# Five groups of 2, 4, 4, 4 and 2 tiles in place of four groups of 4 in a transformer block

**Profiler page.** The page is one execution under the profiler, slowest core; times in us unless marked ns, Lnnn a source line. Parts: engine busy times, 40 slices in busy tenths (PEclk is TensorE's granted clock), DMA queues, the critical chain, the costliest instruction groups (busy, mean ns, idle before and its releaser), DMA issues.

```text
span 281.6 us, 7119 instructions
## 1 busy us (share of the span) xinstructions
PE 263.8 (94%) x3016; PEld 223.8 (79%) x3016; DVE 185.7 (66%) x286; ACT 157.0 (56%) x313; POOL 98.7 (35%) x96
## 2 busy tenths in 40 slices
PE   7996698879998979999999999999999999999995
PEld 7886586757866758889878788989787789988885
DVE  5832525874789967856478968654799865556653
ACT  4326544536856867553657877455566773145540
POOL 1247632621192464240326551602324642040000
PEclk9999658999999999999999999999999999999999
DMA  6241522000010000010200000100000000100002
GB/s 246 100 151 51 174 77 79 5 2 2 0 50 27 2 3 0 2 38 22 66 30 2 0 2 2 37 0 21 22 0 3 2 0 5 54 21 0 0 0 77
DMA packets 6655, 9.70 MB, mean 34 GB/s; under 512 B 992, under 2 KB 5344, under 8 KB 6624
## 3 DMA queue, kind: packets, MB, share of 16 engines
q1 hardware_dynamic: 6336, 8.70, 9.6%
q10 hardware_dynamic: 288, 0.56, 0.5%
HBM read 7.15 MB, written 2.10 MB: 33 GB/s over the span
## 4 chain that ended last, share of the span: by engine, by line
PE 59%; ACT 3%; issue 2%; DVE 2%; POOL 2%; ACTq 0%; DVEq 0%; POOLq 0%
PE ps_m L283 21%; PE ps_m L559 12%; PE ps_a L283 8%; PE ps_c L507 3%; PE ps_a L473 3%; PE ps_c L283 2%; PE ps_a L559 2%; PE ps_c L559 2%; PE ps_c L487 2%; PE ps_a L455 2%; PE ps_c L496 1%; PE ps_c L515 1%; PE ps_a L335 1%; ACT w_raw L811 1%; POOL s_sb L974 1%
## 5 line engine op out<-in xcount | busy, mean ns | idle before, releaser
L283 PE MATMUL ps_m<-h_hi,w_hi 128*128 128x512 f32 x116 | 49.6, 428 | 1.5 <-ACT gate L837 1.5
L283 PE MATMUL ps_m<-h_lo,w_hi 128*128 128x512 f32 x116 | 45.6, 393 | 0.0
L283 PE MATMUL ps_m<-h_hi,w_lo 128*128 128x512 f32 x116 | 45.5, 392 | 0.0
L843 ACT ACTIVATE g_hi<-gate 128x512 fp32r<-128x512 f32 x32 | 20.3, 634 | 37.5 <-DVE gate L1299 37.5
L974 POOL TENSOR_TENSOR s_sb<-s_sb,s_max 128x1024 f32<-128x1024 f32 x12 | 22.9, 1911 | 30.1 <-DVE s_max L1250 30.1
L1291 DVE SCALAR_TENSOR_TENSOR gate<-ps_m,vec,gate 128x512 f32<-128x512 f32 x28 | 20.9, 746 | 14.1 <-PE ps_m L283 11.5
L994 POOL TENSOR_TENSOR g_lo<-gate,g_hi 128x512 fp32r<-128x512 f32 x12 | 15.6, 1297 | 35.1 <-ACT g_hi L843 35.1
L559 PE MATMUL ps_m<-w_hi,g_hi 128*128 128x256 f32 x96 | 27.8, 289 | 0.0
L283 PEld LDWEIGHTS ps_m<-h_hi,w_hi 128*128 128x128 f32 x116 | 21.8, 188 | 7.3 <-ACT gate L837 1.9
L559 PE MATMUL ps_m<-w_lo,g_hi 128*128 128x256 f32 x96 | 27.0, 281 | 0.0
L559 PE MATMUL ps_m<-w_hi,g_lo 128*128 128x256 f32 x96 | 26.9, 281 | 0.0
(11 more groups left out here) (160 smaller groups left out, 639.0 us busy)
## 6 DMA issues: line engine op xcount, KB each, us to landing
w_raw<-weights SPq DMA_DIRECT2D x7, 512.0 KB, 4.3
x_in<-x SPq DMA_DIRECT2D x4, 512.0 KB, 4.0
out<-y SPq DMA_DIRECT2D x16, 128.0 KB, 1.8
s_sb<-mod_w ACTq DMA_DIRECT2D x1, 512.0 KB, 5.0
w_raw<-weights SPq DMA_DIRECT2D x1, 256.0 KB, 6.0
w_pr<-proj_w SPq DMA_DIRECT2D x1, 256.0 KB, 4.1
proj_b<-rows SPq DMA_DIRECT2D x1, 128.0 KB, 5.9
mlp_b<-rows SPq DMA_DIRECT2D x1, 128.0 KB, 4.5
```

Source lines behind the costliest of these rows:

```text
L283: last = pe.matmul(dst, lhs[a][:, k, lhs_at], rhs[b][:, k, rhs_at], start=(k == 0 and (a, b) == PARTS[0]), stop=(k == n - 1 and (a, b) == ...
L843: act.activation(g_hi[:, j, :], gate[:, j % 2, :], ACT.Copy).then_inc(g_hi_done, 1)
```

**Old kernel.**

| what | value |
|---|---|
| time, median of 3 runs (lowest to highest) | 284.88 us (283.55 to 285.68) |
| profiled execution: its time, its span | 283.36 us, 281.6 us |
| PE, DVE, ACT, POOL busy | 263.8, 185.7, 157.0, 98.7 us |
| `PEclk` in the 40 slices of 7 us | 9999658999..., then 9 to the end |
| PE in the chain that ended last | 59% of the span |
| PE idle between two instructions, by releaser, 0 to 75 us | 3.1 us (`o_t`, 4 times), 2.4 (`by_head`), 2.4 (`m_t`), 1.5 (`ident`), 1.2 (`x`) |
| the same, 73 to 282 us | 1.5, 0.8, 0.7 and 0.2 us, once each |

**Task.**

```python
# x (32, 64, 256), cond (32, 256), mask (32, 64); 16 heads of 16
def adaln(x, c, ...):
    sc = silu(c)
    shift = sc @ shift_w.T + shift_b
    scale = clip(sc @ scale_w.T + scale_b + 1.0, 0.1, 10.0)
    norm = maximum(norm2(x, axis=-1) * 256 ** -0.5, 1e-6)
    return x / norm * norm_w * scale[:, None, :] + shift[:, None, :]

x = x + attention(adaln(x, c), mask, qkv_w, proj_w, proj_b)   # masked softmax per head
h1, h2 = split(adaln(x, c) @ w1.T + b1, 2)                    # 2 x 1024
x = x + (silu(h1) * h2) @ w2.T + b2
```

**Change tried.** The group sizes become a table; loops, slices and semaphore counts go by it. The first and the last group have two tiles. Weight chunks are loaded to four buffers (two of them are `gate` and `y`, not yet in use) in place of two. x of group 0 goes to a part of `x1`, so that x of group 1 can be loaded at once into `x_in`. One mask copy is loaded early, and mask table and exponent table are made before the first keys, where 19 `keep_warm` products stood (8 stay); the two `keep_warm` calls inside `first_group` go. Group 1's transposes, K and Q stand between the two tiles of group 0's attention. Copies of the first K and V and one weight split go to VectorE. `last_stage` interleaves the two tiles' attention of the last group with the MLP of the group before.

```diff
-TILES = 4
-GROUPS = BATCH * SEQ // GTOK
+GROUP_TILES = (2, 4, 4, 4, 2)
+GROUPS = len(GROUP_TILES)
+FIRST = tuple(sum(GROUP_TILES[:g]) for g in range(GROUPS + 1))
+TILES = max(GROUP_TILES)
...
+        x_first = x1[:, 2:2 + GROUP_TILES[0], :]
+        raw_bufs = [w_raw[:, 0], w_raw[:, 1], gate[:].rearrange("p i n -> p (i n)"), y[:].rearrange("p t c -> p (t c)")]
...
             def load_w(s):
-                if s >= 2:
-                    wait_w_lo(sp, s - 2)
+                if s >= 4:
+                    wait_w_lo(sp, s - 4)
...
             load_x(0)
+            load_w(0)
             sp.dma_start(vec[:], vecs).then_inc(vec_loaded, 16)
-            load_w(0)
+            sp.dma_start(mask_raw[row_tile(0), :], mask).then_inc(mask_first_loaded, 16)
             load_w(1)
+            load_w(2)
+            load_x(1)
+            load_w(3)
...
@@ first_group on TensorE
                 first_scores(0)
-                v_proj(0, (2, 3))
-                exp_table()
                 first_scores(1)
                 max_transposed(0)
-                mask_table(0)
+                x_transposed(1, ps_m)
+                max_transposed(1)
                 scores_t(0)
-                keep_warm(4)
-                first_scores(2)
-                max_transposed(1)
-                mask_table(1)
+                first_p_times_v(0)
                 scores_t(1)
-                first_p_times_v(0)
-                first_scores(3)
-                max_transposed(2)
+                k_proj(1, (0,))
                 projection(0, 0)
-                scores_t(2)
-                max_transposed(3)
                 first_p_times_v(1)
-                x_transposed(1, ps_m)
-                scores_t(3)
-                projection(0, 1)
-                first_p_times_v(2)
-                pe.wait_ge(first_exp_done, TILES)
-                keep_warm(5, ps_a)
-                projection(0, 2)
-                first_p_times_v(3)
-                k_proj(1, (0,))
-                projection(0, 3)
                 k_proj(1, (1,))
                 q_proj(1, (0,))
+                projection(0, 1)
+                q_proj(1, (1,))
                 x1_transposed(0)
-                q_proj(1, (1,))
-                v_proj(1, range(TILES))
+                v_proj(1)
                 scores(1, 0)
                 mlp_gate(0, 0)
                 scores(1, 1)
                 mlp_up(0, 0)
...
             x_transposed(0)
-            keep_warm(19)
+            mask_table(0)
+            mask_table(1)
+            exp_table()
+            keep_warm(8, ps_a[:, 3, 0:P])
             pe.wait_ge(wk_lo_done, 1)
             k_proj(0)
...
+            def last_stage(g, m):
+                mlp_gate(m, 0)
+                p_transposed(g, 0)
+                mlp_up(m, 0)
+                mlp_gate(m, 1)
+                p_times_v(g, 0)
+                mlp_up(m, 1)
+                mlp_gate(m, 2)
+                p_transposed(g, 1)
+                projection(g, 0)
+                mlp_up(m, 2)
+                mlp_gate(m, 3)
+                p_times_v(g, 1)
+                mlp_up(m, 3)
+                mlp_gate(m, 4)
+                projection(g, 1)
+                mlp_up(m, 4)
+                for j in range(5, FJ):
+                    mlp_gate(m, j)
+                    mlp_up(m, j)
+                x1_transposed(g)
+                mlp_down(m, 0, range(FJ - 2))
+                mlp_down(m, 1, range(FJ - 2))
+                mlp_down(m, 0, range(FJ - 2, FJ))
+                mlp_down(m, 1, range(FJ - 2, FJ))
+                mlp_down(m, 2)
+                mlp_down(m, 3)
```

More of the change, by code:

```diff
@@ L203, in block_kernel, with tok, x_src, wait_x @@
         is0 = lambda g: isinstance(g, int) and g == 0
-        def wait_w_lo(eng, s):
-            eng.wait_ge(w_lo_done, s + 1)
-        last_banks = [ps_a[:, 2, 0:C], ps_a[:, 3, 0:C], ps_c[:, 0, 0:C], ps_c[:, 1, 0:C]]
+        def tok(g):
+            return GROUP_TILES[g] * P
+        def x_src(g):
+            return x_first if is0(g) else x_in
+        def wait_x(eng, g):
+            if is0(g):
+                eng.wait_ge(x_first_loaded, 16)
+            else:
+                eng.wait_ge(x_loaded, 16 * g)
+        def slot_before(g, t):
+            return FIRST[g - 1] + min(t, GROUP_TILES[g - 1] - 1) + 1
+        def wait_w_lo(eng, s):
+            if s == 2:
+                eng.wait_ge(w_lo_by_dve, 1)
+            else:
+                eng.wait_ge(w_lo_done, s + 1 if s < 2 else s)
+        last_banks = [ps_a[:, 2, 0:C], ps_a[:, 3, 0:C]]
         def v_bank(g, t):
@@ L262, in store_y @@
             def store_y(g):
-                for t in range(TILES):
-                    n = TILES * g + t
+                for t in range(GROUP_TILES[g]):
+                    n = FIRST[g] + t
                     sp.wait_ge(ps_m_read, n + 2)
-                    dst = out_v[n] if isinstance(n, int) else out_v[bass.ds(n, 1)].rearrange("a p c -> (a p) c")
-                    sp.dma_start(dst, y[:, t, :]).then_inc(y_free, 16)
+                    sp.dma_start(out_v[n], y[:, t, :]).then_inc(y_free, 16)
             for g in range(1, GROUPS - 1):
@@ L327, in x_transposed @@
                 if bank is ps_m:
-                    pe.wait_ge(maxt_copied, TILES)
+                    pe.wait_ge(v_copied, FIRST[1])
+                    pe.wait_ge(exp_tab_ready, 1)
                 elif not is0(g):
[L330 to L333, removed]
+                    pe.wait_ge(pt_first, FIRST[g] - FIRST[1])
+                    pe.wait_ge(pt_second, FIRST[g] - FIRST[1])
+                for t in range(GROUP_TILES[g]):
+                    pe.wait_ge(x_normed, FIRST[g] + t + 1)
                     for c in range(CK):
                         last = pe.transpose(bank[:, c, t * P:(t + 1) * P], x_nrm[:, t, c * P:(c + 1) * P], ident[:])
-                        if t == TILES - 1:
+                        if t == GROUP_TILES[g] - 1:
                             last.then_inc(xt_done, 1)
@@ L349, in q_proj, with v_proj @@
                 if g == 1:
-                    pe.wait_ge(first_exp_done, TILES)
+                    pe.wait_ge(first_exp_done, FIRST[1])
                 for c in chunks:
-                    product(ps_a[:, c, :], wqk, h1, slice(c * P, (c + 1) * P), slice(0, GTOK), CK).then_inc(q_done, 1)
-            def v_proj(g, tiles):
-                for t in tiles:
+                    product(ps_a[:, c, 0:tok(g)], wqk, h1, slice(c * P, (c + 1) * P), slice(0, tok(g)), CK)\
+                        .then_inc(q_done, 1)
+            def v_proj(g):
+                for t in range(GROUP_TILES[g]):
                     if is0(g):
@@ L476, in p_times_v @@
             def p_times_v(g, t):
-                n = TILES * g + t
-                a = n - TILES
+                n = FIRST[g] + t
+                a = n - FIRST[1]
                 if t > 0:
@@ L510, in x1_transposed @@
             def x1_transposed(g):
-                pe.wait_ge(x1_normed, TILES * g + TILES)
-                pe.wait_ge(x1_done, TILES * g + TILES)
+                pe.wait_ge(x1_normed, FIRST[g + 1])
+                pe.wait_ge(x1_done, FIRST[g + 1])
                 for c in range(CK):
-                    for t in range(TILES):
+                    for t in range(GROUP_TILES[g]):
                         last = pe.transpose(ps_c[:, c, t * P:(t + 1) * P], x1_nrm[:, t, c * P:(c + 1) * P], ident[:])
@@ L571, in last_mlp @@
                         wait_g(m, j)
-                        for t in range(TILES):
+                        for t in range(GROUP_TILES[m]):
                             last = down_chunk(m, t, j, last_banks[t])
@@ L575, in last_mlp, with stage_x @@
                                 last.then_inc(down_done, 1)
-            def early(more):
-                return 2 if more else 6
-            def stage_x(g, m, more):
+            def stage_x(g, m):
                 lead = g == 1
@@ L597, in stage_x, with stage_y @@
                         mlp_gate(m, b + 1)
-                    if more and t == 3:
+                    if t == 3:
                         x_transposed(g + 1)
-                    if t == 3:
                         if m == 0:
-                            wait_w_lo(pe, W_CHUNKS - 2)
                             wait_w_lo(pe, W_CHUNKS - 1)
-                        mlp_down(m, 0, range(early(more)))
+                        mlp_down(m, 0, range(2))
                     projection(g, t)
+            def stage_y(g, m):
+                mlp_down(m, 0, range(2, FJ))
+                mlp_down(m, 1)
+                k_proj(g + 1)
+                x1_transposed(g)
+                q_proj(g + 1)
+                if GROUP_TILES[m] > 2:
+                    mlp_down(m, 2)
+                    scores(g + 1, 0)
+                    v_proj(g + 1)
+                    mlp_down(m, 3)
+                else:
+                    v_proj(g + 1)
+                    scores(g + 1, 0)
+                scores(g + 1, 1)
@@ L700, in w_split_hi, with x_squares @@
```

(174 more changed lines are left out.)

421 lines of the change are left out of this document (191 added, 230 removed).

**Estimate beforehand.** From about 73 us TensorE's products were taken as the bound, before that group 0's attention chain across engines. 284.9 - 21.5 + 12.7 + 3 - 1.5 = 277.6, taken as 276 us for low-clock work removed; range 268 to 283.

**Outcome.** Run time went up by 4.4%.

The changed kernel takes 295.69 us (median of 4 runs, 294.11 to 297.0), the kernel before 284.22 us: a ratio of 1.0437, 95% interval [1.0379, 1.0494]. It is slower by 4%, 11.5 us. The profiled execution took 294.55 us, its span is 292.8 us. (Where an experiment shows two separate sets of times, medians hold both and ratios the lower set alone.)

A forecast was written before the change was run, and what follows sets the result against it.

The forecast's parts named there:

- the sum forecast: First part, up to the first gate product: it would start near 52 us, 21.5 earlier than 73.49.
- loading and norming two tiles in place of four: Start of the first group: the first K product should start about 3 us earlier than 14.35 us.
- two tiles out of the chain: Group 0's attention: two tiles fewer, with projections of neighbouring tiles 5.4 us apart, are worth 10.8 us.
- half of K and Q: First group: half of its K and Q products goes, worth 2.7 us.
- work moved out: First group: mask tables, two V products, 9 warming products leave; group 1's K and Q fill waits: about 5 us.
- what was given back: Dense part and end: 12.7 us for two tiles' attention, plus 3 for small groups, less 1.5 for the tail.
- two tiles of attention in the dense part: Dense part: attention costs 25.4 us for four tiles, so two tiles that now run there cost 12.7.
- all effects of small groups together: Four tiles' attention beside a two-tile MLP: 2 us; smaller products and a second small stage at the end: about 1.
- a shorter tail: End of the kernel: a last MLP of two tiles has a tail 1.5 us shorter.
- low-clock work: The new order also removes work at low clock, so 276 us was taken in place of 277.6.
- The prediction's own way to a slower time: First stretch at half clock into the dense products, small-MLP stage waiting on VectorE: 6 us or more each, 289 us; chance 0.05.

**Why the prediction was wrong.**

The prediction was 276 us, faster; measured were 295.7 us, slower by 4%.

**The main cause.** The last two tiles, as a group of their own, cost 41.9 us: with them left out (and the end as in the kernel before) the kernel took 253.8 us, with them 295.7. In a group of four, two tiles cost 29.5 us on average, half of a full stage of 59.0. The 12.4 us between the two are as much as the whole slowdown of 11.5 us. (By the traces of the back alone it is 10.6 us; single runs of one kernel lie up to 4 us apart.) The pair at the start brought nothing on balance: what it saved was lost again in the two stages behind it. A stage of this kernel is fast because the attention of four tiles, a chain over ScalarE, VectorE and GpSimd, runs under the MLP products of four other tiles. At the end of the changed kernel four tiles of MLP have only two tiles of attention beside them, and then two tiles of MLP stand alone. TensorE is busy for about as long as before (265.8 us against 263.8), but idle for 27.0 us in place of 17.8: the chains are not half as long.

**The first part shortened by the sum forecast, with luck in its terms.** The first gate product of the MLP was put at 52 us, 21.5 earlier; it started at 52.4, 21.1 earlier. But one term was wrong: loading and norming two tiles in place of four was to start the first K product 3 us earlier, and it started 1.3 later, at 15.64 us in place of 14.35, behind the mask tables and at a granted clock of 0.50. From there to the first gate product it took 36.8 us in place of 59.1, 22.4 less, where the other terms (two tiles out of the chain 10.8, half of K and Q 2.7, work moved out 5) had 18.5. That the sum came out is in part chance; no run takes these terms apart.

**The step that failed is what was given back.** The prediction priced two tiles of attention in the dense part at 12.7 us, half of a full stage less its MLP, and all effects of small groups together at 3 us, less 1.5 for a shorter tail: 1.5 net. The traces have 9.0 us behind the first pair and 10.6 at the last pair:

- From the first gate product to the K products of the fourth group: 106.9 us before, 99.1 after. Two tiles of MLP (16.8, half of the 33.6 us of a group of four) have left this stretch, so 90.1 was due, and 9.0 are lost. Here an MLP of two tiles stands beside the attention of four, and in the next stage two tiles' down products are missing among the first scores, where TensorE now waits 1.5 and 2.0 us for the softmax. Of the 9.0 us, 6.8 are more idle time of TensorE (6.4 and 3.6 in the two stages, before 3.2 and none) and about 1.7 (3% of 58.4) go to a granted clock of 0.97 in the second of them. That the first of these stages waits for the other engines was tested: with the small MLP's gate and up products issued twice, 11.5 us of TensorE work more, the kernel took only 5.0 us more (300.7 against 295.7).
- From the K products of the fourth group to the end: 141.3 us after, 101.2 before; 29.5 more was due, 10.6 are lost. Idle time of TensorE is 6.9 of them (9.9 in place of 3.0). From the fifth group's K products to the last MLP it takes 59.1 us; before, with four tiles of attention, it took 64.7, less 12.7 for two of them 52.0: 7.1 lost. The last MLP takes 23.3 us; before, with four tiles, 36.5, less 16.8 19.7: 3.6 lost. Its tail, from the last product to the end, is 2.8 us, before 3.0: 0.2 shorter and not 1.5.

So the sum of spans is -21.1 + 12.7 + 9.0 + 10.6 = 11.2, by which the spans differ. The prediction also took off 1.6 us for low-clock work that the new order would remove; the recorded mean clock fell instead, from 0.976 to 0.959.

**Inside the last stage.** The timeline of PE in the changed kernel, first instruction of gate products 5, 6 and 7 (start, duration, idle before it by releaser; L311 is the product of the split parts, `ps_m` a pair of banks of PSUM, the memory that takes TensorE's products):

```profile
246.75 0.50 PE L311 MATMUL ps_m<-h_hi,w_hi 128*128 128x512 f32 x1 [0.43 <-ACT gate L859]
...
250.77 0.50 PE L311 MATMUL ps_m<-h_hi,w_hi 128*128 128x512 f32 x1 [1.00 <-ACT gate L859]
...
254.58 0.50 PE L311 MATMUL ps_m<-h_hi,w_hi 128*128 128x512 f32 x1 [0.78 <-ACT gate L859]
```

They follow one another by 4.0 and 3.8 us, while gate and up together are 2.7 us of products. All go through the same pair of PSUM banks: ScalarE has to read a gate product before the next may start, and it reads only after it has rounded the last chunk, which VectorE multiplied before. In a full stage, with four tiles' attention in between, this loop does not show: TensorE is idle for 0.1 us from 151.5 to 210.4 us. With gate and up alternating between two pairs of banks, and the order of ScalarE and VectorE eased, these waits vanished and the kernel took 292.4 us, 3.3 less. That agrees with the Trainium skill, "Perfetto Trace Analysis", section "Matmuls", which says that independent groups of matmuls should rotate through PSUM banks so that evacuation overlaps the next group. This stretch became 3.1 us shorter (47.0 to 43.9). Of the other 4.0 of its 7.1 us, 2.4 are two waits of the projection for the attention of its tile (`o_t`), which stood as they were; the rest, 1.6, is not explained. Nor was the last MLP taken apart by a run; its last two down chunks wait 1.1 and 1.3 us for the low part of the gate.

**What it was not.** Four weight buffers, the early load of x and the tables ahead of the keys, put into the kernel before with its groups of four, took 284.9 us against 283.9, ratio 1.0016 [0.9949, 1.0084]: neither loss nor gain. The copies that moved to VectorE and the new order of products were not tested apart from the split. The front of the change as a whole is 0.9 us better than its fair share (253.8 us with the last pair left out, against 284.2 - 29.5 = 254.7, an estimate for 14 tiles of the kernel before): what a short first group gained, the two stages behind it took back.

**What stays open is the clock's share.** In the two profiles the mean granted clock fell from 0.976 to 0.959, which is 12.0 us of lost clock in place of 6.8; over all runs it was 0.943 to 0.961 after and 0.952 to 0.982 before. It fell between 10 and 60 us, and once more to 0.86 between 110 and 120, behind a stretch in which TensorE was busy for 6.4 of 10 us; from 151.5 us to the end the row has 1.00. So it belongs to the sum of the front, which came out even, and cannot explain the back. A run with more warming products in the front's waits was to settle its share and does not: two executions took 290.5 us and two 298.5, and the profile of one of the longer shows the first K products at half pace up to 21 us, so the clock had not been held. Up to 5 us may be had there, or not. The prediction's own way to a slower time (half clock and VectorE in the stage with the small MLP, 289 us) named half of the mechanism (the stage with a small MLP did wait), but put no more than one chance in twenty on it, and didn't look at the end.

**What to carry to other kernels.**

Where work bound by different engines is interleaved as here, price a change of group size by the shorter of the two partners: a small group leaves its neighbour with less cover, and the sum of products doesn't show it. In this kernel there were two such stages behind the pair at the start and two at the pair at the end, and each end gave back about 10 us. Before splitting the end, look at what paces the loop when nothing stands between its products (the banks, and the order on ScalarE), because that loop may never have been seen in a full stage.

**What the hardware showed that was not expected.**

TensorE was busy through the whole of 10 to 20 us in the changed kernel (as the profile models it) and yet had a mean granted clock of 0.66, between the levels of 1.2 and 2.4 GHz: it fell to 0.50 behind 10 us and rose at 17. So a full busy row did not hold the clock here. The 64 mask products of 32 rows and 64 columns that start at 9.14 us are not the cause by themselves: in two other runs with the same first products (the last stage on two pairs of banks, the small MLP's products issued twice) the clock stood at 0.50 by 8.5 and 9.0 us, ahead of their first mask product at 9.54 and 9.36. What made it fall stays open.

The clock row can also read too high at the start of a profile. In the run with more warming products it shows 1.00 from the start, while the first K products are 0.21 us apart up to 21.15 us and 0.12 apart after.

Two VectorE additions of 512 columns with both inputs in SBUF took 4.34 us in the changed kernel, while GpSimd subtracted two weight chunks; two such additions took 1.28 us in the kernel before with GpSimd quiet. Before, then after, timeline of VectorE, then of GpSimd after:

```profile
69.55 1.28 DVE L1172 TENSOR_TENSOR h_full<-h_full,shift 128x512 f32<-128x512 f32 x2
```

```profile
28.62 4.34 DVE L1242 TENSOR_TENSOR h_full<-h_full,shift 128x512 f32<-128x512 f32 x2
```

```profile
27.29 5.13 POOL L1043 TENSOR_TENSOR w_lo<-w_raw,w_hi 128x1024 fp32r<-128x1024 f32 x2 [5.25 <-DVE m_hl L1286]
```

The Trainium skill, "SBUF — State Buffer", section "SBUF: two separate sides", says that a VectorE instruction with two SBUF inputs and a GpSimd instruction that reads SBUF exclude each other for the length of an instruction; the 3.1 us more here agree with that: the two additions end at 30.2 and 33.0 us, each 0.5 to 0.6 us behind the end of a subtraction.
